# Value products of two attentions: one block of four key chunks a group in place of two blocks of two

### What is the reference?

```python
scores = jnp.einsum('bqhd,bkhd->bhqk', q, k) * scale          # first: causal
scores = jnp.where(causal[None, None], scores, -jnp.inf)
attn = jax.nn.softmax(scores, axis=-1)
ctx = jnp.einsum('bhqk,bkhd->bqhd', attn, v).reshape(B, S, E)
...
scores = jnp.einsum('bhqd,bhkd->bhqk', Q, K) * SCALE + 0.1 * influence[:, None]   # second
attn = jax.nn.softmax(scores, axis=-1)
out = jnp.einsum('bhqk,bhkd->bhqd', attn, V)
```

### What does the change do?

The value products of a group were issued in two blocks, chunks 0 and 1 at the group's step 3 and chunks 2 and 3 at its step 7. After the change all four chunks are issued in one block at step 5. The products, their operands and their order are the same, and nothing else is touched.

```diff
-                    if within(behind[0]) and u == 1 and j in (1, 3):
-                        weigh_values(*behind, j - 1)
-                        weigh_values(*behind, j)
+                    if within(behind[0]) and u == 1 and j == 2:
+                        for k in range(T):
+                            weigh_values(*behind, k)
```

### What did one profiled run look like?

How to read it: one execution, slowest core, us unless ns; L and a number is a source line. 1 busy time by engine, 2 the same in 40 slices (tenths; PEclk the granted TensorE clock), 3 DMA queues, 4 the chain that set the end, 5 groups by cost and what they waited for, 6 DMA issues and landing times. The chain is left out here.

```text
span 1834.6 us, 26895 instructions
## 1 busy us (share of the span) xinstructions
PE 1491.7 (81%) x8757; PEld 883.6 (48%) x8757; DVE 1270.8 (69%) x3284; ACT 1026.4 (56%) x1749; POOL 814.5 (44%) x927
## 2 busy tenths in 40 slices
PE   4788887369989899587779999999995866999980
PEld 1444555134445444343334554555552745777760
DVE  1657667478888887358777777877873554888875
ACT  2444654226666666324546777767775533777762
POOL 2133334366666654425731121122002555688875
PEclk8898989669999999679869999999997778999995
DMA  7600000142222221000434444444420012344415
GB/s 220 234 1 1 1 1 1 39 107 74 72 71 71 71 77 28 17 0 1 111 87 128 122 106 106 119 120 121 100 47 24 24 57 83 105 132 140 123 57 137
DMA packets 104522, 143.78 MB, mean 78 GB/s; under 512 B 31906, under 2 KB 72867, under 8 KB 101808
## 3 DMA queue, kind: packets, MB, share of 16 engines
q1 hardware_dynamic: 99392, 133.59, 26.1%
q0 software_dynamic: 4992, 8.48, 1.4%
HBM read 103.93 MB, written 57.22 MB: 88 GB/s over the span
## 5 line engine op out<-in xcount | busy, mean ns | idle before, releaser
L1093 DVE TENSOR_REDUCE ctx_nm<-ctx_s 128x1 f32<-128x512 f32 x496 | 319.7, 680 | 88.9 <-PE ctx_s L1249 88.2
L1093 DVE TENSOR_REDUCE rope_nm<-rope_s 128x1 f32<-128x128 f32 (+3 forms) x512 | 227.0, 478 | 60.7 <-PE rope_s L1252 58.9
L1526 ACT ACTIVATE ctx_probs<-ctx_st 128x1024 f32<-128x1024 f32 x192 | 190.4, 1023 | 89.8 <-PE ctx_st L1634 86.3
L1526 ACT ACTIVATE rope_probs<-rope_st 128x1024 f32<-128x1024 f32 (+1 forms) x256 | 171.5, 702 | 118.0 <-PE rope_st L1634 116.7
L1249 PE MATMUL ctx_s<-att_kst,att_qst 96*128 96x512 f32 x496 | 211.3, 459 | 18.7 <-DVE ctx_nm L1093 7.8
L1634 PE MATMUL ctx_st<-att_qst,att_kst 98*128 98x512 f32 x512 | 164.5, 404 | 2.3 <-ACT ctx_probs L1526 1.5
L1249 PE MATMUL rope_s<-att_kst,att_qst 96*128 96x128 bf16 (+3 forms) x512 | 149.0, 311 | 16.5 <-DVE rope_nm L1093 13.9
L1249 PEld LDWEIGHTS ctx_s<-att_kst,att_qst 96*128 96x128 f32 x496 | 95.7, 193 | 127.4 <-DVE ctx_nm L1093 52.2
L1367 POOL TENSOR_SCALAR_AFFINE_SELECT rope_probs<-rope_probs 128x256 f32<-128x256 f32 x256 | 98.3, 412 | 118.3 <-ACT rope_probs L1526 117.2
L2908 DVE TENSOR_TENSOR sw_hf<-sw_silu,sw_u 128x512 f32<-128x512 f32 x124 | 84.5, 682 | 91.9 <-ACT sw_silu L2666 49.7
L2666 ACT ACTIVATE sw_silu<-sw_g 128x512 f32<-128x512 f32 x124 | 74.3, 599 | 124.9 <-PE sw_g L110 96.4
(11 more groups left out here) (418 smaller groups left out, 3506.6 us busy)
## 6 DMA issues: line engine op xcount, KB each, us to landing
sw_raw<-in_L_ffn_all SPq DMA_DIRECT2D x24, 768.0 KB
sw_xs<-in_pad SPq DMA_DIRECT2D x65, 260.0 KB, 8.8
ctx_halves<-att_qk SPq DMA_DIRECT2D x24, 512.0 KB, 5.7
att_qst<-ctx_contexts SPq DMA_DIRECT2D x32, 384.0 KB
att_kst<-ctx_contexts SPq DMA_DIRECT2D x32, 384.0 KB
rope_halves<-att_qk SPq DMA_DIRECT2D x32, 256.0 KB, 3.2
att_qst<-rope_halves SPq DMA_DIRECT2D x32, 192.0 KB, 2.9
att_kst<-rope_halves SPq DMA_DIRECT2D x32, 192.0 KB, 3.3
```

Source lines behind the costliest of these rows:

```text
L1093: nc.vector.tensor_reduce(nm[:, g, j * T + t:j * T + t + 1], bank("s", b, n)[:, 0:keys], AXX, ALU.max, negate=True).then_inc(s_used, 1)
L1526: nc.scalar.activation(prob(n // GH % 2, n % GH)[:, u * units[0]:u * units[0] + units[u]], st_bank[u][:, 0:units[u]], ACT.Exp, scale=SCALE ...
```

### How fast was the old version?

| what | before |
|---|---|
| time, median of 3 | 1831.14 us |
| profiled execution: time, span | 1836.31 us, 1834.6 us |
| PE / DVE / ACT / POOL busy, share of span | 81% / 69% / 56% / 44% |
| first attention, first to last value product | 416.0 to 750.3 us, 32 groups |
| 600 to 660 us (first attention): PE, DVE, ACT busy | 53.76, 47.49, 36.75 us |
| 450 to 750 us: PE waited for DVE `rope_nm` / ACT `rope_probs` | 9.7 us, 27 times / 9.4 us, 23 times |
| second attention, first to last value product | 961.7 to 1393.7 us, 32 groups |
| 1100 to 1300 us (second attention): PE waited for DVE `ctx_nm` | 3.8 us, 10 times |
| 1100 to 1300 us: DVE waited for PE `ctx_s` | 40.4 us, 42 times |

### What happened to the run time?

Slower: a run takes 2.2% more time than it did.

The changed kernel takes 1870.59 us (median of 8 runs) against 1832.74 us before: ratio 1.0215, 95% interval 1.0192 to 1.0239, so about 38 us or 2% slower. The profiled execution of the changed kernel took 1884.72 us, 14 us over the median, and its span is 1883.0 us; stage lengths read from it are therefore somewhat too long, and prices are taken from the timed ratios where there are any. Its mean granted clock, 0.890 of full speed, is also the lowest of the eleven executions of the changed kernel (0.890 to 0.901, median 0.898), so its trace shows more of the lower clock than most executions have.

The account below looks back on a forecast made before the run. TensorE was taken to set the pace, with VectorE close behind: 13 us gained against about 34 us of added TensorE waits, some soaked up by existing waits, for a net loss of 12 us: 1843 us, range 1820 to 1868.

Parts of the forecast that it names:

- The gain: Both attentions, TensorE's path: one entry and exit of the value products saved a group, 64 times 0.20 us, 13 us.
- The idle time behind a block: Second attention: VectorE idles about 2.9 us behind one joined block, against about 2.4 us a group behind two blocks.
- VectorE's work evenly (0.80 of a group): Second attention: VectorE's own work is 0.80 of a 13.7 us group, 10.9 us; with 2.9 us idle, 13.8 us.
- the waits of TensorE that are added: Between blocks TensorE waits for VectorE: 0.4 to 0.8 us a group in second attention, 0.3 to 0.6 in first; about 34 us.
- a part soaked up: Waits already there absorb some of the about 34 us added, leaving a net loss of 12 us; no separate size given.

### Why the prediction had the direction right and the size wrong

The prediction was slower, 1843 us with a range of 1820 to 1868; the measured time is 1870.6 us, 38 us above the kernel before and not 12. In what follows a round is one batch, 32 steps in four groups of eight; steps 3, 5 and 7 are those of a group, steps 18 and above those of a round.

**The main cause.** In the kernel before, the second block of the third group stood at step 23 of a round, where VectorE comes to work that has nothing to do with the scores: the statistics of the second layer norm, 0.86 us. The trace of the kernel before shows them inside the block, with 0.58 us of idle time behind. The change put the joined block at step 21. VectorE then idles through the block and the output projection behind it (3.82 us) and does the statistics afterwards, in front of the maxima for which TensorE waits. Measured: the joined blocks at step 7 of each group instead of 5 took 1844 us, 10 above the kernel before and not 38; moving only the block of step 21 to 23 brought back about 18 us; with the blocks at step 7 and the layer norm's work one step later, outside the block, the time rose again from 1844 to 1860 us; and leaving out three of the four statistics, 9 us of VectorE's time in all, made the changed kernel 13 us (by the medians) to 17 us (by the ratios) faster but did nothing for the kernel with the blocks at step 7 (1844.57 against 1844.17 us).

**The gain was sized rightly.** It was put at 13 us for 64 entries and exits saved. In the second attention the trace shows 3.57 us for the joined block against twice 1.85 us, and 0.10 us of a second entry saved: 0.23 us a group. In the first it shows 2.29 us against 1.64 and 0.79 us: 0.14 us a group. Together that is an estimate of 12 us. The Trainium skill, page "TensorEngine Tiling (Array Packing)", section "Key Properties", says that a change of tiling mode drains TensorE; the 0.10 us at the entry and 0.11 us at the exit of the 32-column products agree with it.

**The idle time behind a block was right for a block alone.** It was put at 2.9 us for the joined block. Behind a joined block that a score product follows directly it is 2.72 us (step 5 of a round of the changed kernel) and 2.91 us (a round of the kernel with the blocks at step 7). Behind the block at step 21 it is 3.82 us, as the output projection adds 0.91 us without a score. Over the second attention VectorE's waits for scores grew from 83.0 to 109.3 us, 0.8 us a group, not the 0.5 us that the prediction reckoned with.

**The step that failed: a mean per group in place of the steps.** The prediction spread VectorE's work evenly (0.80 of a group), priced the waits of TensorE that are added at about 34 us, and let some of them be soaked up by waits that were there already. The work isn't even. Which of it a block covers is set by the step at which the block stands, and the prediction treated the move from steps 3 and 7 to step 5 as if only the number and the length of the blocks changed. The same joined blocks at step 7 and not at step 5 of their groups are worth 26 to 29 us. With about 12 us gained and 38 lost, the added cost is about 50 us, and not 34; of a part soaked up, the sum leaves no sign.

**The clock was left out.** In one round of the profiled execution of the changed kernel TensorE waited 0.39, 0.18 and 0.20 us for VectorE within 3 us; the granted clock of that 7 us stretch was 1.00 and that of the next 0.52, nearly all of it at the lower of its two levels (1.2 GHz), and a pair of score matmuls took 1.05 us in place of 0.63. The same waits were not followed by the lower clock in every round: step 25 took 2.04 us in each of five rounds, and the clock was low in step 28 in three of them. In the second attention of this execution the clock averages 0.96 where it was 0.99, but it is the execution with the lowest clock of eleven. By the medians of the executions (0.898 of a span of 1868 us, and 0.903 of one of 1831 us with the kernel before) the lower clock holds at most 13 of the 38 us, an estimate. The traces also show it where 9 us of VectorE's work came to cost 13 to 17 us: with three of the four statistics left out, step 25 of the second attention gives back exactly the 0.58 us that was taken away, and steps 27 to 29, partly at the lower clock before and never now, another 0.87 us a round. Part of that 0.87 us is owed to the profiled execution with its low clock. The Trainium skill, page "TensorE: Matmul & The Clock Gate", section "HAM oscillation — how this bites in real kernels", describes a TensorE that waits about 3 to 5 us for a DMA again and again and then does its next work at the lower clock. The rows here agree in that the lower clock follows waits; these waits are for VectorE and of 0.2 to 0.4 us, far shorter than those of the page.

**What stays open.** Even with the blocks at step 7 the kernel is 10 us slower than before, though an estimated 12 us of entries and exits are saved. Two blocks of two at steps 5 and 7, with nothing saved, were 8 us slower than at 3 and 7, with PE's waits for the maxima in the first attention up from 10.6 to 16.6 us. With the joined block at step 7 these waits are 20.6 us. So crowding the blocks costs something by itself, but how these 22 us (10 and 12) split was not measured. The trace of the kernel before suggests one part that no run tested: its blocks at steps 3 and 11 of a round also covered a multiplication of VectorE. In the round shown TensorE made value products from about 1121.7 to 1123.55 us, and VectorE this:

```profile
1122.53 0.48 DVE L1442 TENSOR_TENSOR ctx_o<-ctx_ot,ctx_rc 128x128 f32<-128x128 f32 x2
```

That multiplication stands at steps 3 and 11 of every round, and no joined block does, whether at step 5 or at step 7 of its group. In the first attention a part of the loss of the place is elsewhere (step 18, 2.70 us against 2.03 us, a wait for VectorE too) and was seen in the trace only. Halving the row maxima that VectorE takes (over 256 of 512 keys) in both kernels didn't remove the loss but halved it to 19 us, with a new wait for the load of the keys (12.7 us in the first attention); that part was not taken apart. What the output projection costs by standing right behind the block at step 21 was not measured either.

### What carries over to other kernels?

Where two engines are both near full, as TensorE (0.97) and VectorE (0.80) are in the second attention here, a long block on one of them is cheaper if the other has work of its own to do meanwhile: list, step by step, what the other engine's program does during the block, and put the block where its side work stands. A mean busy share hides this; two steps' difference in place was worth 26 to 29 us, over twice the net cost of the joining itself (10 us). Where a block has to be moved, look at the clock as well as the waits: here some of the short waits were followed by several us at the lower clock.

### What did the runs show that was not expected?

- Three waits of 0.2 to 0.4 us, in a stretch in which TensorE was busy for 6.43 of 7 us, were followed by 7 us with a granted clock of 0.52; in other rounds the same waits were not.
- A layer norm's four statistics of 128 x 128 take 0.86 us and one 0.28 us; taking three away changed the kernel's time by 13 to 17 us in 16 rounds, or by nothing that can be measured, with the place of another engine's block.
- In the second attention the f32 products with 32 columns take about 0.43 us for each set of four at the full clock in both kernels; joining saves only a last set's surplus (0.54 us) and an entry.
